# Inverse norms of q and k: a maximum and a power of -0.5 on GpSimd in place of guard, logarithm, exponential and three Newton operations

## The chip, the cores and the metric

The kernel runs on all 8 cores of one Trainium2 chip, each core on its own 256 tokens of width 128. The metric is the device time of one launch in microseconds, that of the slowest core. The engines are called TensorE (PE in the profile, with PEld for its weight loads), VectorE (DVE), ScalarE (ACT), GpSimd (POOL) and SyncE (SP, which issues the DMAs).

## What is computed

The program is a chain of four levels over a residual stream. Levels 1 and 2 each hold a stack of local-attention layers, 2 layers with 8 heads and windows of 64 tokens, and 6 layers with 16 heads and windows of 32. One layer is, cut to what matters here:

```python
def l2norm(t):
    return t / jnp.maximum(jnp.linalg.norm(t, axis=-1, keepdims=True), 1e-12)

def layer(x, ...):
    h = shift_token(x)
    q, k, v = jnp.split(h @ wqkv, 3, axis=-1)          # heads of 64
    q, k = l2norm(q) * qs, l2norm(k) * ks
    q, k = rotary_xpos(q, k)
    o = local_attention(q, k, v)                       # softmax(8 q k^T + mask) v
    x = x + o @ wo
    h = layer_norm(shift_token(x)) @ w1 + b1
    a, g = jnp.split(h, 2, axis=-1)
    return x + (a * gelu(g)) @ w2 + b2
```

The inverse norm of a head's row of 64 numbers is one number: per token and unit of 8 heads there are 8 for q and 8 for k.

## The kernel before

`local_stack` (line 500) runs one stack. The 256 tokens lie in two tiles of 128, and a stage s is one tile of one layer, so there are S = 2 x depth stages: 4 in the first stack and 12 in the second. The heads go in units u of 8: one unit a stage in the first stack, two, called a and b, in the second. So there are 28 units in all. Beside the first stack the delta rule of level 1 runs in the same engines' queues, beside the second a causal attention.

The order of the work is written out by hand. `TWO_UNITS` (line 421) and `ONE_UNIT` (line 460) are lists of ticks; in each tick every engine has a list of tasks in the order in which its queue gets them. `a` and `b` are the units of the present stage, `pa` and `pb` those of the stage before, and `p` the stage before, whose output projection, layer norm and MLP run while the units of the present stage are made. `run` (line 644) issues them. The engines meet through semaphores alone, and each engine takes its queue strictly in order.

What a unit's q and k go through, with the line numbers that the profile shows:

- TensorE projects into one of two PSUM banks that are used in turn (L687, one 512-column product, recorded as two). The bank of q is free for v once q has been rotated.
- ScalarE squares it (L869), VectorE multiplies it with cosine and sine tables (`rotate`, L1033 and L1037), and GpSimd adds the two halves (`add`, L965).
- `norms` on VectorE sums the squares of each head (L1048) into `ss` and guards the sum from below by 1e-24 (L1050).
- `unit_scale` on ScalarE makes a first inverse root in `rn`: logarithm (L879) and exponential of -0.5 times it (L881).
- `refine` on VectorE does one Newton step in three operations: two of `newton_step` (L188, L190) and one that leaves -2 times the inverse norm in `rn` (L1056).
- `unit` multiplies the rotated q or k by the inverse norms (L974), on GpSimd; in the first stack unit_q is on VectorE.
- TensorE transposes the result (L677), ScalarE keeps it (L896 for q, L904 for k), and the scores follow. As q and k each carry a factor of -2, `exps` scales by 8/4.

Of the stage before, around it: the output projection (L754), the residual (`after_attention`, L1088), centring (L761), its square on ScalarE (L935), the variance (L767), `norm_scale` on ScalarE (L939, L941), `gain` on VectorE (L1094), `norm_rough` on GpSimd (L982), and `norm` on VectorE (L188, L190, L1103, L1106), whose last two write hn. The gate product (L774) waits for hn; up, gelu, hidden and down follow, and `after_mlp` (L1120) adds to the stream, on which the next stage's projections wait.

Of the kernel before, what the change touches and what calls it, by code (L numbers as in the profile page):

```python
# [23 lines left out]
P = 128  # L24
# [37 lines left out]
class Stage:  # L62
# [20 lines left out]
    def sem(self, name):  # L83
        if name not in self.sems:
            self.sems[name] = self.ctx.enter_context(self.nc.semaphore(f"{self.tag}_{name}"))
        return self.sems[name]
# [107 lines left out]

REFINED = 3

# [213 lines left out]
def paced(first, rate, until, later):  # L410

    def ended(tick):
# [9 lines left out]
    {"tensor": "weigh:pa q:a probs:pb k:a weigh:pb turn_out:pa",  # L422
     "scalar": "square_q:a exps:pb square_k:a keep_out:pa keep_v:a square_q:b unit_scale:a",
     "vector": "rotate_q:a rotate_k:a",
     "gpsimd": "add_k:a add_q:a unit_q:a"},
    {"tensor": "",
     "scalar": "keep_out:pb",
     "vector": "normal:pb norms_q:a norms_k:a rotate_q:b refine:a norms_k:b",
     "gpsimd": "add_q:b"},
# [8 lines left out]
    {"tensor": "turn_k:a var:p",  # L438
     "scalar": "unit_scale:b keep_k:a norm_scale:p",
     "vector": "norms_q:b gain:p",  # L440
     "gpsimd": ""},
    {"tensor": "",
     "scalar": "",
     "vector": "refine:b norm:p",
     "gpsimd": "unit_q:b norm_rough:p"},
    {"tensor": "",
# [18 lines left out]
    {"tensor": "",  # L465
     "scalar": "unit_scale:a",
     "vector": "norms_q:a",
     "gpsimd": "add_q:a add_k:a"},
    {"tensor": "v:a out:p",
     "scalar": "keep_v:a",  # L470
     "vector": "rotate_k:a refine:a after_attention:p unit_q:a",
     "gpsimd": "unit_k:a norm_rough:p"},
    {"tensor": "centre:p turn_q:a var:p",
# [26 lines left out]
def local_stack(core, level, depth, heads, window, side):  # L500
# [66 lines left out]
    with Stage(core) as st:  # L567
# [36 lines left out]
        norm_step = st.sb("norm_step", [P, P])  # L604
        rn_step = st.sb("rn_step", [P, 16])
        hn = st.sb("hn", [P, P])
# [257 lines left out]
        def scalar(act):  # L864
            def square(u, kind):
                if u >= 1:
                    act.wait_ge(sem(("q_summed", "k_summed")[kind]), u)
                act.wait_ge(sem(("q", "k")[kind]), u + 1)
                act.activation(sq[:, kind, :], wide_bank(("q", "k")[kind], u),  # L869
                               ACT.Square).then_inc(sem(("q_squared", "k_squared")[kind]), 1)  # L870

            def unit_scale(u):

                act.wait_ge(sem("q_guarded"), u + 1)
                act.wait_ge(sem("k_guarded"), u + 1)
                if u >= 2:
                    act.wait_ge(sem("q_unit"), u - 1)
                    act.wait_ge(sem("k_unit"), u - 1)
                act.activation(rn[:, u % 2, :], ss[:, u % 2, :], ACT.Ln, scale=float(2 ** 20)).then_inc(sem("ln"), 1)  # L879
                act.wait_ge(sem("ln"), u + 1)  # L880
                act.activation(rn[:, u % 2, :], rn[:, u % 2, :], ACT.Exp, scale=-0.5,  # L881
                               bias=core.c["small"][:, 3:4]).then_inc(sem("unit_scale"), 1)

            def exps(u, i):
                act.wait_ge(sem("turned"), turn(("probs", "probs2")[i], u))
                if u >= 2:
                    act.wait_ge(sem("weighed"), u - 1)

                act.activation(prT[:, u % 2, cols(i, BANK)], psum[:, TURN, :], ACT.Exp,  # L889
                               scale=8.0 / 4.0).then_inc(sem("turn_kept"), 1)  # L890

# [57 lines left out]
            def table_set(name):  # L949
# [6 lines left out]
            return run(act, "scalar", {  # L956
                "square_q": lambda u: square(u, 0), "square_k": lambda u: square(u, 1), "unit_scale": unit_scale,
                "exps": lambda u: exps(u, 0), "exps2": lambda u: exps(u, 1), "keep_q": keep_q, "keep_k": keep_k,
# [3 lines left out]
        def add(engine, u, kind):  # L962
# [3 lines left out]
                                 ALU.add).then_inc(sem(("q_sum", "k_sum")[kind]), 1)  # L966

        def unit(engine, u, kind):

            engine.wait_ge(sem("refined"), REFINED * (u + 1))  # L970
            engine.wait_ge(sem(("q_sum", "k_sum")[kind]), u + 1)
            if u >= 2:
                engine.wait_ge(sem("turned"), turn(("turn_q", "turn_k")[kind], u - 2))
            engine.tensor_tensor(qn[:, kind, u % 2, :].rearrange("p (h d) -> p h d", h=8),  # L974
                                 cs[:, kind, u % 3, :].rearrange("p (h d) -> p h d", h=8),
                                 over(rn[:, u % 2, 8 * kind:8 * kind + 8], [1, 8], [0, DH]),
                                 ALU.mult).then_inc(sem(("q_unit", "k_unit")[kind]), 1)
# [6 lines left out]
        def rotary_work(engine):  # L984

            return {"norm_rough": lambda s: norm_rough(engine, s),
                    "add_q": lambda u: add(engine, u, 0), "add_k": lambda u: add(engine, u, 1),
                    "unit_q": lambda u: unit(engine, u, 0), "unit_k": lambda u: unit(engine, u, 1)}

        def gpsimd(pool):  # L990
            pool.memset(kT[:, :, :, 0:W], 0.0).then_inc(sem("k_pad"), 1)
            pool.memset(va[:, :, :].rearrange("p r (h d) -> p r h d", d=DH + 1)[:, :, :, DH:], 1.0).then_inc(sem("v_ones"), 1)
            pool.wait_ge(*norm_first["done"])
            return run(pool, "gpsimd", rotary_work(pool))

        def vector(dve):
# [44 lines left out]
            def norms(u, kind):  # L1041

                summed, guarded = (sem(("q_", "k_")[kind] + name) for name in ("summed", "guarded"))
                at = ss[:, u % 2, 8 * kind:8 * kind + 8]
                dve.wait_ge(sem(("q_squared", "k_squared")[kind]), u + 1)
                if u >= 2:
                    dve.wait_ge(sem("refined"), REFINED * (u - 1))
                dve.tensor_reduce(at, sq[:, kind, :].rearrange("p (h d) -> p h d", h=8), AX.X, ALU.add).then_inc(summed, 1)  # L1048
                dve.wait_ge(summed, u + 1)
                dve.tensor_scalar(at, at, 1e-24, None, ALU.max).then_inc(guarded, 1)  # L1050

            def refine(u):

                dve.wait_ge(sem("unit_scale"), u + 1)
                newton_step(dve, rn[:, u % 2, :], ss[:, u % 2, :], 0.0, rn_step[:, :], sem("refined"), REFINED * u)
                dve.scalar_tensor_tensor(rn[:, u % 2, :], rn_step[:, :], -3.0, rn[:, u % 2, :], ALU.add,  # L1056
                                         ALU.mult).then_inc(sem("refined"), 1)

# [76 lines left out]
            for layer in range(min(2, depth)):  # L1135
                tables(layer)
            work = {"rotate_q": lambda u: rotate(u, 0), "rotate_k": lambda u: rotate(u, 1),
                    "norms_q": lambda u: norms(u, 0), "norms_k": lambda u: norms(u, 1), "refine": refine,
                    "less_top": less_top, "normal": normal, "after_attention": after_attention, "gain": gain, "norm": norm,
# [1572 lines left out]
```

## Time and profile before

| what | us |
|---|---|
| median of 3 runs (634.11 to 635.92) | 634.49 |
| span of the profiled execution, slowest core (core 3) | 633.2 |
| spans of the other cores | 621.6 to 631.5 |
| TensorE busy (weight loads 343.4 beside it) | 497.2 |
| VectorE busy | 441.0 |
| ScalarE busy | 303.3 |
| GpSimd busy | 191.1 |

The profile gives the span from the first to the last instruction of its slowest core; the runs' time includes what lies around it, and the profiled execution's span stands 1.3 us below the median of the runs. The granted TensorE clock was 0.90 in the mean on that core and between 0.89 and 0.92 on all. Busy time is summed over instructions, and an instruction that is held inside the engine counts as busy.

### The profile page before, as it was taken

What the parts mean: (1) busy time and instruction counts of PE and PEld (TensorE: products, weight loads), DVE (VectorE), ACT (ScalarE), POOL (GpSimd) and SP (SyncE); (2) the same over time, 40 slices, a digit from 0 to 9 for tenths busy, and PEclk for the clock granted to TensorE, in tenths of its full rate; (3) what the DMA queues carried; (4) which work ended last, traced back from release to release, by engine and by line L of the source; (5) the groups of instructions that cost most, each with busy time, mean ns of one, the idle gap of its engine ahead of it and who ended that gap; (6) DMA issues with size and microseconds to landing.
All of it is one profiled execution on the core that took longest, in us unless ns stands there. A gap on an engine that the chain in (4) does not pass through costs nothing. (4 is left out here: it accounts for less than half of the span.)

```text
span 633.2 us, 14742 instructions; the slowest of 8 cores (621.6 to 633.2 us)
## 1 busy us (share of the span) xinstructions
PE 497.2 (79%) x5794; PEld 343.4 (54%) x5794; DVE 441.0 (70%) x964; ACT 303.3 (48%) x627; POOL 191.1 (30%) x180
## 2 busy tenths in 40 slices
PE   4795477877535798898898898989989756699996
PEld 3694254655421556556566564565555542367774
DVE  3756557866464476988988979878879636856773
ACT  3442222543522355655666566666676432353432
POOL 1440313212002432614424325235244105602230
PEclk9998668978967588999999999999999876799998
DMA  8803400000034500151133024015011007057700
GB/s 237 265 7 69 163 2 18 1 9 18 2 53 147 184 23 16 27 183 34 26 124 93 15 67 163 15 27 201 4 26 28 9 1 199 21 196 229 220 2 8
DMA packets 29267, 49.58 MB, mean 78 GB/s; under 512 B 4752, under 2 KB 22032, under 8 KB 28304
## 3 DMA queue, kind: packets, MB, share of 16 engines
q1 hardware_dynamic: 28928, 48.52, 25.3%
q8 instruction: 46, 0.75, 0.5%
q14 instruction: 21, 0.17, 0.1%
q10 hardware_dynamic: 272, 0.13, 0.1%
HBM read 35.82 MB, written 6.42 MB: 67 GB/s over the span
## 5 line engine op out<-in xcount | busy, mean ns | idle before, releaser
L965 POOL TENSOR_TENSOR s_cs<-s_cs,s_sn 128x512 f32<-128x512 f32 x56 | 70.5, 1268 | 197.9 <-DVE s_sn L1037 197.9
L687 PE MATMUL psum<-s_wqkv,s_ya 128*128 128x512 f32 x168 | 95.1, 664 | 30.1 <-DMA s_wqkv<-in_l_wqkv 16.1
L974 POOL TENSOR_TENSOR s_qn<-s_cs,s_rn 128x512 f32<-128x512 f32 x52 | 54.6, 1051 | 47.6 <-DVE s_rn L1056 47.5
L869 ACT ACTIVATE s_sq<-psum 128x512 f32<-128x512 f32 x56 | 33.3, 595 | 57.4 <-PE psum L687 57.0
L687 PEld LDWEIGHTS psum<-s_wqkv,s_ya 128*128 128x128 f32 x168 | 27.7, 203 | 59.7 <-DVE s_sn L1037 35.1
L1033 DVE TENSOR_TENSOR s_cs<-psum,s_tab 128x512 f32<-128x512 f32 x56 | 38.4, 686 | 20.9 <-ACT s_sq L869 20.7
L677 PE MATMUL psum<-pack_first,s_qn 128*128 128x128 f32 x224 | 39.4, 304 | 11.8 <-DVE s_qn L974 6.5
L919 ACT ACTIVATE s_va<-psum 64x256 f32<-64x256 f32 x96 | 36.3, 378 | 12.6 <-PE psum L687 11.6
L951 ACT ACT_TABLE_LOAD x32 | 41.1, 1283 | 0.6
L1048 DVE TENSOR_REDUCE s_ss<-s_sq 128x8 f32<-128x512 f32 x56 | 37.9, 677 | 0.7 <-ACT s_sq L869 0.4
L1037 DVE TENSOR_TENSOR s_sn<-psum,s_tab 128x512 f32<-128x512 f32 x56 | 38.0, 678 | 0.0
L677 PEld LDWEIGHTS psum<-pack_first,s_qn 128*128 128x128 f32 x224 | 27.5, 153 | 18.1 <-DVE s_qn L974 7.9
L1907 POOL TENSOR_TENSOR s_expert_weights_low<-s_expert_weights,s_expert_weights_high 128x512 fp32r<-128x512 f32 (+1 forms) x17 | 25.8, 1536 | 35.4 <-ACT s_expert_weights_high L1901 35.4
L1050 DVE TENSOR_SCALAR s_ss<-s_ss 128x8 f32<-128x8 f32 x56 | 32.3, 577 | 1.9
L754 PEld LDWEIGHTS psum<-s_oT,s_wo 128*128 128x128 f32 x224 | 28.2, 196 | 8.8 <-issue 7.0
L2206 PE MATMUL psum<-s_rS,s_qv 128*128 128x384 f32 x64 | 27.0, 520 | 7.3 <-DVE s_raw L2463 5.4
L2414 POOL TENSOR_TENSOR s_sp<-s_sp,s_mx 128x1024 f32<-128x1024 f32 x8 | 15.1, 1894 | 54.5 <-DVE s_mx L2440 54.5
L774 PE MATMUL psum<-s_hn,s_w 128*128 128x128 f32 x96 | 16.3, 311 | 18.8 <-DVE s_hn L1106 18.8
L1939 PE MATMUL psum<-s_expert_x_high,s_expert_weights_low 128*128 128x256 f32 x84 | 30.1, 358 | 0.4 <-DVE s_expert_hid L2036 0.4
L904 ACT ACTIVATE s_kT<-psum 128x512 f32<-128x512 f32 x28 | 16.5, 590 | 28.3 <-PE psum L677 28.3
L738 PEld LDWEIGHTS psum<-s_vb,s_prT 64*32 64x32 f32 (+1 forms) x832 | 21.0, 111 | 16.3 <-ACT s_prT L889 14.3
L754 PE MATMUL psum<-s_oT,s_wo 128*128 128x128 f32 x224 | 28.6, 281 | 1.4 <-ACT s_oT L930 1.4
(395 smaller groups left out, 1216.0 us busy)
## 6 DMA issues: line engine op xcount, KB each, us to landing
s_wqkv<-in_l_wqkv SPq DMA_DIRECT2D x6, 1536.0 KB, 8.9
rel_d<-s_raw SPq DMA_DIRECT2D x8, 768.0 KB, 4.0
s_vb<-s_va SPq DMA_DIRECT2D x72, 65.0 KB, 2.0
s_rel<-rel_d SPq DMA_DIRECT2D x8, 512.0 KB, 5.2
s_w<-in_l_w SPq DMA_DIRECT2D x8, 384.0 KB, 8.5
s_wo<-in_l_wo SPq DMA_DIRECT2D x6, 512.0 KB, 8.6
s_expert_weights<-in_l_wg SPq DMA_DIRECT2D x8, 192.0 KB, 5.7
s_expert_weights<-in_l_wu SPq DMA_DIRECT2D x8, 192.0 KB, 5.7
```

The costliest lines, as they stand in the source:

```text
L677: mm = pe.transpose(psum[:, TURN, cols(j, P)], src(j), ident[:, :])
L687: pe.matmul(wide_bank(kind, u), ya[:, tile(s)], wqkv[:, (s // 2) % 2, cols(i * U + g, BANK)], start=True, stop=True).then_inc(sem(done), 1)
L754: mm = pe.matmul(narrow_product, wo[:, (s // 2) % 2, i, :], oT[:, s % 2, i, :], start=(i == 0), stop=(i == 4 * U - 1), skip_group_check=True)
L869: act.activation(sq[:, kind, :], wide_bank(("q", "k")[kind], u), ACT.Square).then_inc(sem(("q_squared", "k_squared")[kind]), 1)
L919: last = act.activation(va[DH * e:DH * e + DH, r, :].rearrange("p (c j d) -> p c j d", c=2, j=4)[:, c, :, 0:DH], src[DH * c:DH * c + DH, : ...
L951: return lambda s: act.preload_act_table_set(name)
L965: engine.tensor_tensor(cs[:, kind, u % 3, :], cs[:, kind, u % 3, :], sn[:, kind, u % 2, :], ALU.add).then_inc(sem(("q_sum", "k_sum")[kind] ...
L974: engine.tensor_tensor(qn[:, kind, u % 2, :].rearrange("p (h d) -> p h d", h=8), cs[:, kind, u % 3, :].rearrange("p (h d) -> p h d", h=8), ...
L1033: dve.tensor_tensor(cs[:, kind, u % 3, :].rearrange("p (h d) -> p h d", h=8), x, over(tab[:, layer % 2, t, 2 * kind, :], [0, 8], [1, DH]), ...
L1037: dve.tensor_tensor(y.rearrange("p h (f d) -> p h f d", f=2), swapped, over(tab[:, layer % 2, t, 2 * kind + 1, :], [0, 8], [hd, 2], [1, hd ...
L1048: dve.tensor_reduce(at, sq[:, kind, :].rearrange("p (h d) -> p h d", h=8), AX.X, ALU.add).then_inc(summed, 1)
L1050: dve.tensor_scalar(at, at, 1e-24, None, ALU.max).then_inc(guarded, 1)
```

## The change

`norms` keeps only the sum. `unit_scale` moves to GpSimd and makes the inverse norm in two operations: the maximum with 1e-24, and a power with exponent -0.5, which is read from a one-column tile that a memset fills at the start of the stack. `refine` is gone, and nothing is left of a Newton step for q and k. As `rn` now holds the inverse norm without the factor -2, the scale in `exps` is 8. In GpSimd's queue `unit_scale` stands right ahead of the unit_q of its unit in the second stack, and ahead of unit_k in the first.

```diff
-     "scalar": "square_q:a exps:pb square_k:a keep_out:pa keep_v:a square_q:b unit_scale:a",
+     "scalar": "square_q:a exps:pb square_k:a keep_out:pa keep_v:a square_q:b",
      "vector": "rotate_q:a rotate_k:a",
-     "gpsimd": "add_k:a add_q:a unit_q:a"},
+     "gpsimd": "add_k:a add_q:a unit_scale:a unit_q:a"},
...
-     "vector": "normal:pb norms_q:a norms_k:a rotate_q:b refine:a norms_k:b",
+     "vector": "normal:pb norms_q:a norms_k:a rotate_q:b norms_k:b",
...
-     "scalar": "unit_scale:b keep_k:a norm_scale:p",
+     "scalar": "keep_k:a norm_scale:p",
...
-     "vector": "refine:b norm:p",
-     "gpsimd": "unit_q:b norm_rough:p"},
+     "vector": "norm:p",
+     "gpsimd": "unit_scale:b unit_q:b norm_rough:p"},
...
-     "scalar": "unit_scale:a",
+     "scalar": "",
...
-     "vector": "rotate_k:a refine:a after_attention:p unit_q:a",
-     "gpsimd": "unit_k:a norm_rough:p"},
+     "vector": "rotate_k:a after_attention:p unit_q:a",
+     "gpsimd": "unit_scale:a unit_k:a norm_rough:p"},
...
                act.activation(prT[:, u % 2, cols(i, BANK)], psum[:, TURN, :], ACT.Exp,
-                               scale=8.0 / 4.0).then_inc(sem("turn_kept"), 1)
+                               scale=8.0).then_inc(sem("turn_kept"), 1)
...
+        def unit_scale(engine, u):
+
+            engine.wait_ge(sem("q_summed"), u + 1)
+            engine.wait_ge(sem("k_summed"), u + 1)
+            if u == 0:
+                engine.wait_ge(sem("minus_half"), 1)
+            if u >= 2:
+                engine.wait_ge(sem("q_unit"), u - 1)
+                engine.wait_ge(sem("k_unit"), u - 1)
+            engine.tensor_scalar(rn[:, u % 2, :], ss[:, u % 2, :], 1e-24, None, ALU.max).then_inc(sem("guarded"), 1)
+            engine.wait_ge(sem("guarded"), u + 1)
+            engine.tensor_tensor(rn[:, u % 2, :], rn[:, u % 2, :], over(minus_half[:, :], [0, 16]),
+                                 ALU.pow).then_inc(sem("unit_scale"), 1)
...
         def unit(engine, u, kind):
 
-            engine.wait_ge(sem("refined"), REFINED * (u + 1))
+            engine.wait_ge(sem("unit_scale"), u + 1)
...
         def gpsimd(pool):
+            pool.memset(minus_half[:, :], -0.5).then_inc(sem("minus_half"), 1)
...
                 if u >= 2:
-                    dve.wait_ge(sem("refined"), REFINED * (u - 1))
+                    dve.wait_ge(sem("guarded"), u - 1)
                 dve.tensor_reduce(at, sq[:, kind, :].rearrange("p (h d) -> p h d", h=8), AX.X, ALU.add).then_inc(summed, 1)
-                dve.wait_ge(summed, u + 1)
-                dve.tensor_scalar(at, at, 1e-24, None, ALU.max).then_inc(guarded, 1)
```

The old `unit_scale` on ScalarE and `refine` on VectorE are removed with it.

## Rows read from the trace of the kernel before

**Rows 1.** Busy time by stretch: start:end, length, each engine's busy us, clock, DMA.

```profile
188.00:500.00 312.00, 266.86 (x4083) 170.60 (x4084) 247.42 (x523) 184.17 (x393) 114.55 (x110) 0.94 0.23 73
```

**Rows 2.** Waits from 200 to 490 us: who, for whom: total us, times, longest.

```profile
POOL s_qn L974 <- DVE s_rn L1056: 45.2, 23, 2.7
PEld psum L687 <- DVE s_sn L1037: 31.2, 24, 2.7
```

**Rows 3.** Groups from 180 to 500 us: busy us, mean ns, idle before.

```profile
L1050 DVE TENSOR_SCALAR s_ss<-s_ss 128x8 f32<-128x8 f32 x48 | 29.1, 605 | 1.7
...
L881 ACT ACTIVATE s_rn<-s_rn,pack_first 128x16 f32<-128x16 f32 x24 | 7.4, 308 | 0.8
...
L879 ACT ACTIVATE s_rn<-s_ss 128x16 f32<-128x16 f32 x24 | 5.2, 216 | 19.3 <-DVE s_ss L1050 19.3
...
L188 DVE TENSOR_TENSOR s_rn_step<-s_rn 128x16 f32<-128x16 f32 x24 | 4.5, 187 | 3.3 <-ACT s_rn L881 3.3
...
L1056 DVE SCALAR_TENSOR_TENSOR s_rn<-s_rn_step,s_rn 128x16 f32<-128x16 f32 x24 | 4.2, 175 | 0.8
```

**Rows 4.** Timeline of VectorE in one stage: start us, length us, what.

```profile
374.12 0.72 DVE L1120 SCALAR_TENSOR_TENSOR s_ya<-psum,s_cols,s_ym 64x128 f32<-64x128 f32 x2 [1.10 <-PE psum L790]
...
381.98 1.13 DVE L1050 TENSOR_SCALAR s_ss<-s_ss 128x8 f32<-128x8 f32 x1
383.02 0.67 DVE L1048 TENSOR_REDUCE s_ss<-s_sq 128x8 f32<-128x512 f32 x1
...
383.91 0.69 DVE L1033 TENSOR_TENSOR s_cs<-psum,s_tab 128x512 f32<-128x512 f32 x1
...
388.20 0.58 DVE L1088 TENSOR_TENSOR s_ym<-s_ya,psum 64x128 f32<-64x128 f32 x2 [0.16 <-PE psum L754]
...
392.02 0.78 DVE L188 TENSOR_TENSOR s_norm_step<-s_rstd 128x128 f32<-128x128 f32 x1 [0.49 <-ACT s_rstd L941]
...
393.21 1.04 DVE L1103 SCALAR_TENSOR_TENSOR s_hn<-s_norm_step,s_rough 128x128 f32<-128x128 f32 x1
...
398.97 0.72 DVE L1120 SCALAR_TENSOR_TENSOR s_ya<-psum,s_cols,s_ym 64x128 f32<-64x128 f32 x2 [1.09 <-PE psum L790]
```

**Rows 5.** Timeline of ScalarE in the same stage.

```profile
382.35 0.60 ACT L869 ACTIVATE s_sq<-psum 128x512 f32<-128x512 f32 x1
...
390.34 0.22 ACT L879 ACTIVATE s_rn<-s_ss 128x16 f32<-128x16 f32 x1 [0.70 <-DVE s_ss L1050]
...
391.28 0.36 ACT L939 ACTIVATE s_rstd<-psum,pack_first 128x128 f32<-128x128 f32 x1
```

**Rows 6.** Timeline of GpSimd in the same stage.

```profile
380.59 2.49 POOL L965 TENSOR_TENSOR s_cs<-s_cs,s_sn 128x512 f32<-128x512 f32 x2 [11.33 <-DVE s_sn L1037]
385.77 1.04 POOL L974 TENSOR_TENSOR s_qn<-s_cs,s_rn 128x512 f32<-128x512 f32 x1 [2.70 <-DVE s_rn L1056]
...
391.60 1.04 POOL L974 TENSOR_TENSOR s_qn<-s_cs,s_rn 128x512 f32<-128x512 f32 x1 [1.32 <-DVE s_rn L1056]
392.60 0.50 POOL L982 TENSOR_TENSOR s_rough<-s_gained,s_rstd 128x128 f32<-128x128 f32 x1
393.07 1.04 POOL L974 TENSOR_TENSOR s_qn<-s_cs,s_rn 128x512 f32<-128x512 f32 x1
```

**Rows 7.** Timeline of TensorE in the same stage.

```profile
385.25 1.13 PE L687 MATMUL psum<-s_wqkv,s_ya 128*128 128x512 f32 x2 [0.84 <-DVE s_sn L1037]
...
394.63 0.94 PE L774 MATMUL psum<-s_hn,s_w 128*128 128x128 f32 x6 [1.28 <-DVE s_hn L1106]
```

**Rows 8.** Timeline of VectorE in a stage of the first stack.

```profile
126.96 1.26 DVE L190 SCALAR_TENSOR_TENSOR s_rn_step<-s_ss,s_rn_step 128x16 f32<-128x16 f32 x1
```

**Rows 9.** Groups of GpSimd over the span, by shape.

```profile
L965 POOL TENSOR_TENSOR s_cs<-s_cs,s_sn 128x512 f32<-128x512 f32 x56 | 70.5, 1268 | 197.9 <-DVE s_sn L1037 197.9
...
L982 POOL TENSOR_TENSOR s_rough<-s_gained,s_rstd 128x128 f32<-128x128 f32 x16 | 7.9, 496 | 47.0 <-ACT s_rstd L941 41.6 <-DVE s_gained L1094 5.3
```

**Rows 10.** The guard's line alone: count, shortest, median and longest ns, first and last start.

```profile
L1050 DVE TENSOR_SCALAR s_ss<-s_ss x56: 170/518/1141, 69.8 to 489.7; 128x8 f32<-128x8 f32 x56
```

More of the change, by code:

```diff
@@ L191, in newton_step @@
     dve.wait_ge(done, first + 2)
-REFINED = 3
 def layernorm(core, st, name, src, dst, eps, banks, gain=None, bias=None, room=None):
@@ L604, in local_stack @@
         norm_step = st.sb("norm_step", [P, P])
-        rn_step = st.sb("rn_step", [P, 16])
+        minus_half = st.sb("minus_half", [P, 1])
         hn = st.sb("hn", [P, P])
@@ L870, in square @@
                                ACT.Square).then_inc(sem(("q_squared", "k_squared")[kind]), 1)
[L872 to L882, printed above, removed]
             def exps(u, i):
@@ L956, in scalar @@
             return run(act, "scalar", {
-                "square_q": lambda u: square(u, 0), "square_k": lambda u: square(u, 1), "unit_scale": unit_scale,
+                "square_q": lambda u: square(u, 0), "square_k": lambda u: square(u, 1),
                 "exps": lambda u: exps(u, 0), "exps2": lambda u: exps(u, 1), "keep_q": keep_q, "keep_k": keep_k,
@@ L984, in rotary_work @@
         def rotary_work(engine):
-            return {"norm_rough": lambda s: norm_rough(engine, s),
+            return {"norm_rough": lambda s: norm_rough(engine, s), "unit_scale": lambda u: unit_scale(engine, u),
                     "add_q": lambda u: add(engine, u, 0), "add_k": lambda u: add(engine, u, 1),
@@ L1041, in norms @@
             def norms(u, kind):
-                summed, guarded = (sem(("q_", "k_")[kind] + name) for name in ("summed", "guarded"))
+                summed = sem(("q_", "k_")[kind] + "summed")
                 at = ss[:, u % 2, 8 * kind:8 * kind + 8]
@@ L1046, in norms @@
                 if u >= 2:
-                    dve.wait_ge(sem("refined"), REFINED * (u - 1))
+                    dve.wait_ge(sem("guarded"), u - 1)
                 dve.tensor_reduce(at, sq[:, kind, :].rearrange("p (h d) -> p h d", h=8), AX.X, ALU.add).then_inc(summed, 1)
-                dve.wait_ge(summed, u + 1)
-                dve.tensor_scalar(at, at, 1e-24, None, ALU.max).then_inc(guarded, 1)
[L1052 to L1057, printed above, removed]
             def bank_scores():
@@ L1137, in vector @@
             work = {"rotate_q": lambda u: rotate(u, 0), "rotate_k": lambda u: rotate(u, 1),
-                    "norms_q": lambda u: norms(u, 0), "norms_k": lambda u: norms(u, 1), "refine": refine,
+                    "norms_q": lambda u: norms(u, 0), "norms_k": lambda u: norms(u, 1),
                     "less_top": less_top, "normal": normal, "after_attention": after_attention, "gain": gain, "norm": norm,
```

## The prediction, made before the change was run

> **What bounds the kernel now.** I read the busy time by stretch first. The six layers of the second stack lie between 188 and 500 us; no engine is full there: TensorE is busy for 267 us of 312, VectorE 247, ScalarE 184, GpSimd 115 [rows 1]. So a chain that passes from engine to engine sets the time. The list of waits says where it crosses the rotary work: matrix loads for the next projection wait 31.2 us for the rotation on VectorE, and GpSimd waits 45.2 us for refined inverse norms [rows 2]. VectorE's groups give the weight of what the change touches: 48 guards at 605 ns, and 24 each of three Newton operations, of which the first took 187 ns and the last 175 [rows 3].
>
> Then I followed one stage of that stack in order of time. A stage lasts 24.85 us, from the residual addition at 374.12 to the one at 398.97 [rows 4]; stages s = 1 to 11, that is 11 of them, have both units a and b and the MLP of the stage before. Its chain: GpSimd adds the two rotated halves of unit a at 380.59; VectorE runs from the guard at 381.98 through k's reduction at 383.02 to the rotation of q:b at 383.91, which ends at about 385.12, and the projection of v:b starts on it at 385.25 [rows 4, 7]. The output projection and the residual at 388.20 follow, then centring, variance, ScalarE's norm_scale at 391.28, VectorE's norm from 392.02, and the gate product at 394.63, which starts 1.28 us after its engine went idle, for hn [rows 4, 5, 7]. From there gelu, down and the next residual follow in order.
>
> Two things stretch that chain. The guard of q:a took 1.13 us, where the shortest of its kind took 0.17, and it ends when GpSimd's two additions end (380.59 + 2.49 = 383.08) [rows 4, 6, 10]. And hn's L1103 took 1.04 us, ending at 394.25, just behind the last GpSimd multiplication (393.07 + 1.04 = 394.11), unit_k:b [rows 4, 6]. The trace thus shows a VectorE operation that has to outlast a GpSimd one. The Trainium skill (SBUF — State Buffer, Who interferes with whom) says that a VectorE instruction with two SBUF inputs is blocked by a GpSimd instruction that reads SBUF, for all of it. For L1103 the sum below keeps this hold; were there none, hn would come some 0.9 us earlier in each stage and the gain would be about 10 us larger.
>
> **Removed from VectorE.** Per stage four guards and six Newton operations: in the second stack 29.1 us of guards, and 4.5 + 4.2 us for two of the three Newton groups, the third lying between them with a similar size, so about 42 us [rows 3]. Only part is on the chain. Between the reductions of q:a and k:a the guard costs 383.02 - 381.98 = 1.04 us, and behind k:a's reduction some 0.2 more. q:b's rotation can't move by all of it: its square on ScalarE runs from 382.35 to 382.95 [rows 5], so it starts near 382.97 instead of 383.91. The gain there is 0.9 us; v:b, the output projection, the residual and centring inherit some 0.85 (TensorE's k:b product stands ahead of v:b). The Newton operations and the guard of k:b lie behind q:b's rotation and beside the output projection; I cost their removal at nothing, under its cover, and the cover stays.
>
> **Removed from ScalarE.** Ln and Exp, 5.2 + 7.4 us in that stack [rows 3]. The second pair of a stage counts: it stands at 390.34, where it waits for the guard of q:b, ahead of keep_k:a and norm_scale, which starts at 391.28 [rows 5]. With both gone and the variance 0.85 us earlier, norm_scale comes near 389.8, 1.5 us earlier. Its result is late no more; the next to be late is GpSimd.
>
> **Added to GpSimd.** Per unit one maximum M and one power X, on 16 columns, in its queue ahead of unit_q. The queue has one order, so everything behind pays: unit_q, add_q:b, unit_k:a, add_k:b, the second M and X, unit_q:b, norm_rough, unit_k:b. The memset of the constant is one small instruction at the start of each stack, beside weight loads: nothing. M is bounded by 0.17 us, the guard's shortest time on VectorE [rows 10], and by 0.27: two-input operations here took 1268 ns for 512 columns and 496 for 128, which is 2.0 ns a column on 0.24 us, so 0.27 at 16 [rows 9]. I take 0.25 with its semaphore.
>
> X has no row. From below: a power priced as an addition, 0.27 us. In the middle: ScalarE's logarithm and exponential took 0.216 + 0.308 = 0.524 us for the same columns [rows 3], and for 512 columns GpSimd took 1.27 against ScalarE's 0.60, 2.1 times [rows 5, 9]; 0.524 x 2.1 = 1.1 us. From above: double the whole 512-column addition, that is 64 additions' work for each of 16 columns, 2.5 us; no row excludes more. A power is a logarithm and an exponential, so I take the middle, **1.1 us**. The Trainium skill (GPSIMD Engine Reference, Engine selection) advises VectorE for elementwise work, as GpSimd is about twice as slow on two-input operations. Were the power only such an operation, the skill's factor on VectorE's 0.17 us would make an estimate of 0.35 us, near the cheap rival's time; no row here shows it for a power.
>
> **The new chain.** GpSimd, from the end of its two additions: 383.08, then 2 (M + X), and four multiplications at 1.04, two additions at 1.27 and norm_rough at 0.50 [rows 6, 9], 7.2 us in all. That ends unit_k:b at 383.08 + 0.5 + 7.2 + 2X = 390.8 + 2X, against 394.11 now: even at X = 1.66, and 1.1 us earlier at X = 1.1. No wait breaks it there: k:b's square ends near 385.0 on ScalarE; a reduction of 0.67 and a rotation of 1.3 behind it end near 387.0, ahead of the addition for k:b; the residual from 387.35 takes 0.6 and q:b's reduction 0.7 more, to 388.65, ahead of the second maximum. turn_q:a and turn_k:a need their units by about 387.1 and 388.5; they stand ready at 385.5 and 387.8. So 11 stages x 1.13 = 12.4 us.
>
> In the first stack there are four units, each unit_q being on VectorE. In one stage a Newton operation took 1.26 us, where its like takes 0.18 [rows 3, 8]: it stood under GpSimd's addition for k. VectorE loses both guards and the three operations, but unit_q waits for the power behind that addition, and the delta rule sets its own pace beside it. From 0 to 1.8 us a stage; I take 0.4, 1.6 us. Sum: **14 us**.
>
> All rows come from the profiled execution, whose span is 633.2 us on the slowest core; the median of the runs is 634.49, 1.3 us above, so the execution is an ordinary one. The sum goes off the median: 634.5 - 14 = **620.5 us**. A change under 0.3% (1.9 us) can't be told from none.
>
> **Rivals.**
> 1. The forecast, X from 0.8 to 1.5: 612 to 630 us. Chance 0.38.
> 2. A cheap power, X near 0.27. Then GpSimd waits for q:b's reduction (388.65), unit_k:b ends at 391.75, and TensorE's own queue ahead of the gate product begins to count: 2.3 us a stage at best, 25 us, and up to 5 in the first stack: 604 to 612. For it: only 16 columns. Against: nothing in the trace makes a transcendental as cheap as an addition. Chance 0.22.
> 3. Slower: GpSimd becomes the bound. The idle time that covers it, 2.70 us ahead of unit_q:a and 1.32 ahead of unit_q:b [rows 6], is used up; from X = 1.66 on each further 1 us costs 2 us a stage, 22 us in all and some 4 in the first stack. At 2.5 us: 11 x 1.7 + 3 = 22 us, 656. For it: GpSimd is the slower engine and its queue holds norm_rough and both units. Against: it is busy only 37% of the stretch. Chance 0.32.
> 4. No change: X within 0.1 us of 1.66, or v:b and hn merely wait for something else in their place. 633 to 636. Chance 0.08.
>
> **Numbers.** The likeliest case gives 620.5. The range runs from 607 to 656: it leaves out the fastest corner (0.05) and powers beyond 2.5 us (0.15). Faster is cases 1 and 2, 0.60; same 0.08; slower 0.32.
>
> **What would show it.** In the profile after: a power on GpSimd of about 1.1 us, 28 times; no guards, so k:a's reduction straight behind q:a's; norm_scale some 1.5 us earlier against the residual, and L1103 still ending with unit_k:b; stages near 23.7 us. Wrong would be: a power outside 0.8 to 1.5; norm_rough the last to arrive at VectorE by far; or stage lengths unchanged although the power is short, which would say that TensorE's queue or the next transposes hold the stage.

## The result: slower by 9.5%, and the profile after

The changed kernel took 694.07 us in the median of 4 runs (690.62 to 699.22), the kernel before 634.42 beside it; the ratio is 1.095, with a 95% interval from 1.091 to 1.099. The forecast was 620.5 us with a range of 607 to 656, so both the sign and the range missed. The profiled execution has a span of 692.1 us on its slowest core. In some executions of the runs below one die ran at a lower clock than the other; all ratios leave these out, and where a median contains them, the ratio is the number to read.

The page of the kernel after, its first section. Against the table of before, VectorE lost 52 us of busy time, ScalarE 12, and GpSimd gained 89; the span grew by 59.

```profile
PE 527.0 (76%) x5794; PEld 368.6 (53%) x5794; DVE 389.1 (56%) x824; ACT 291.8 (42%) x571; POOL 280.1 (40%) x238
```

The second stack by stretch, as in [rows 1], now from 188 to 560 us. VectorE is busy for 212 of 372 us, GpSimd for 190, and the granted TensorE clock is 0.83 where it was 0.94.

```profile
188.00:560.00 372.00, 298.83 (x4099) 196.07 (x4098) 211.79 (x425) 176.63 (x349) 190.10 (x161) 0.83 0.20 62
```

The costliest groups on GpSimd, by shape. The first line is the answer to the largest question: the power took 2.92 us for 16 columns, 28 times. The maximum took the 0.25 that was assumed. Addition, multiplication and norm_rough take about what they took before [rows 6, 9].

```profile
L966 POOL TENSOR_TENSOR s_rn<-s_rn,s_minus_half 128x16 f32<-128x16 f32 x28 | 81.9, 2924 | 2.3
L952 POOL TENSOR_TENSOR s_cs<-s_cs,s_sn 128x512 f32<-128x512 f32 x56 | 70.5, 1268 | 213.5 <-DVE s_sn L1039 213.5
L975 POOL TENSOR_TENSOR s_qn<-s_cs,s_rn 128x512 f32<-128x512 f32 x52 | 56.2, 1081 | 2.2
...
L983 POOL TENSOR_TENSOR s_rough<-s_gained,s_rstd 128x128 f32<-128x128 f32 x16 | 7.5, 467 | 44.2 <-ACT s_rstd L928 40.9 <-DVE s_gained L1087 3.4
L964 POOL TENSOR_SCALAR s_rn<-s_ss 128x16 f32<-128x16 f32 x28 | 7.0, 252 | 0.1
```

GpSimd's timeline in one stage of the second stack, which answers to [rows 6]; it is the stage just ahead of that one in the program's order. No wait for another engine is left between the additions and the last multiplication. From the end of the two additions (391.59) to the end of unit_k:b (405.15) it is 13.56 us; before it was 11.03.

```profile
389.09 2.50 POOL L952 TENSOR_TENSOR s_cs<-s_cs,s_sn 128x512 f32<-128x512 f32 x2 [14.33 <-DVE s_sn L1039]
391.56 0.25 POOL L964 TENSOR_SCALAR s_rn<-s_ss 128x16 f32<-128x16 f32 x1
391.89 2.92 POOL L966 TENSOR_TENSOR s_rn<-s_rn,s_minus_half 128x16 f32<-128x16 f32 x1
394.90 1.04 POOL L975 TENSOR_TENSOR s_qn<-s_cs,s_rn 128x512 f32<-128x512 f32 x1
...
399.69 2.92 POOL L966 TENSOR_TENSOR s_rn<-s_rn,s_minus_half 128x16 f32<-128x16 f32 x1
402.70 1.04 POOL L975 TENSOR_TENSOR s_qn<-s_cs,s_rn 128x512 f32<-128x512 f32 x1
403.70 0.46 POOL L983 TENSOR_TENSOR s_rough<-s_gained,s_rstd 128x128 f32<-128x128 f32 x1
404.11 1.04 POOL L975 TENSOR_TENSOR s_qn<-s_cs,s_rn 128x512 f32<-128x512 f32 x1
```

VectorE's timeline in the same stage, which answers to [rows 4]. The two reductions now stand back to back (1.27 us for both at 389.77), as forecast. But L1096, the old L1103, waits 3.04 us for norm_rough, and the stage lasts 411.39 - 382.23 = 29.16 us, where the same one took 25.25 before (348.87 to 374.12).

```profile
382.23 0.72 DVE L1113 SCALAR_TENSOR_TENSOR s_ya<-psum,s_cols,s_ym 64x128 f32<-64x128 f32 x2 [2.26 <-PE psum L789]
...
389.77 1.27 DVE L1050 TENSOR_REDUCE s_ss<-s_sq 128x8 f32<-128x512 f32 x2
...
400.55 0.29 DVE L188 TENSOR_TENSOR s_norm_step<-s_rstd 128x128 f32<-128x128 f32 x1 [2.72 <-ACT s_rstd L928]
...
404.27 1.04 DVE L1096 SCALAR_TENSOR_TENSOR s_hn<-s_norm_step,s_rough 128x128 f32<-128x128 f32 x1 [3.04 <-POOL s_rough L983]
...
411.39 0.71 DVE L1113 SCALAR_TENSOR_TENSOR s_ya<-psum,s_cols,s_ym 64x128 f32<-64x128 f32 x2 [1.35 <-PE psum L789]
```

TensorE's timeline there, which answers to [rows 7], and the stretch behind it. The transposes of k:a wait 1.35 us for unit_k:a, the engine does nothing from 397.2 to 398.2, and then the granted clock is 0.51 in the mean, the lower of its two levels (1.2 GHz), for 10.4 us. The six gate products took 1.65 us instead of 0.94. From hn to the next residual it is 5.76 us (405.63 to 411.39), before it was 4.39 (from 394.58, where hn's last operation ended, to 398.97).

```profile
398.22 1.06 PE L676 MATMUL psum<-pack_first,s_qn 128*128 128x128 f32 x4 [1.35 <-POOL s_qn L975]
...
405.68 1.65 PE L773 MATMUL psum<-s_hn,s_w 128*128 128x128 f32 x6 [0.77 <-DVE s_hn L1099]
```

```profile
398.20:408.60 10.40, 9.61 (x93) 6.44 (x94) 3.25 (x6) 4.03 (x7) 6.79 (x6) 0.51 0.04 9
```

How long the clock stays low differs from stage to stage. The rows below are a stage of the kernel before, the one just shown, and a later one of the changed kernel. In each of the ten stages behind the first residual of the second stack the changed kernel has one such stretch, of 3.4 to 10.4 us, and the stage shown has the longest; the kernel before has one in the last of these stages alone. The length of a single wait does not decide it: before, the wait of 1.28 us ahead of the gate product [rows 7] was followed by no fall. Here the wait of 1.35 us came behind two others, of 0.65 and 0.50, and TensorE was busy for 2.37 of the 4.2 us up to 398.2. What decides between the two cases is not shown.

```profile
374.12:398.97 24.85, 22.34 (x355) 13.88 (x358) 20.30 (x42) 16.55 (x36) 9.50 (x9) 1.00 0.39 138
```

```profile
382.23:411.39 29.16, 25.05 (x354) 16.38 (x352) 18.12 (x36) 14.66 (x29) 15.74 (x13) 0.82 0.06 15
...
471.03:499.95 28.92, 24.40 (x357) 15.55 (x357) 16.35 (x33) 15.74 (x31) 15.72 (x13) 0.94 0.36 118
```

The timelines cut each of these ten stages in three: from the residual to the end of the two additions of unit a on GpSimd, from there to the end of unit_k:b, and from there to the next residual. The means, in us:

| kernel | to the end of the two additions | to the end of unit_k:b | to the next residual | stage |
|---|---|---|---|---|
| before | 9.17 | 11.03 | 5.03 | 25.22 |
| changed | 9.07 | 13.56 | 7.02 | 29.64 |

So of the 4.42 us that a stage got longer, 2.53 lie in GpSimd's chain and 1.99 behind it, where TensorE works at the lower clock; the first part got 0.10 shorter.

Where the 59 us lie, by the residuals (L1120 before, L1113 after): the last one of the first stack comes 9.7 us later (179.32 and 189.01); the first of the second stack another 5.2 later; the ten stages behind it took 252.2 us before and 296.4 after, which is 44.2. The rest of the program takes as long as before. In the first stack VectorE's unit_q waits for the power, and TensorE's transposes for unit_q (20.3 us, where it was 7.9 before); these are two lines of the list of waits of the kernel after:

```profile
PEld psum L676 <- DVE s_qn L975: 20.3, 4, 7.9
...
DVE s_qn L975 <- POOL s_rn L966: 16.0, 4, 4.7
```

### The profile page after: what moved, and what is told of

Its sections match the earlier page's. It is cut to its first block and busy times, and to the rows that moved or that the text cites. A ratio compares the mean times of both kernels' runs of the same rounds, so it can differ in the third digit from the quotient of the medians.

```text
span 692.1 us, 14606 instructions; the slowest of 8 cores (681.1 to 692.1 us)
## 1 busy us (share of the span) xinstructions
PE 527.0 (76%) x5794; PEld 368.6 (53%) x5794; DVE 389.1 (56%) x824; ACT 291.8 (42%) x571; POOL 280.1 (40%) x238
## 5 line engine op out<-in xcount | busy, mean ns | idle before, releaser
L676 PE MATMUL psum<-pack_first,s_qn 128*128 128x128 f32 x224 | 48.9, 357 | 65.8 <-POOL s_qn L975 45.0
L966 POOL TENSOR_TENSOR s_rn<-s_rn,s_minus_half 128x16 f32<-128x16 f32 x28 | 81.9, 2924 | 2.3
L676 PEld LDWEIGHTS psum<-pack_first,s_qn 128*128 128x128 f32 x224 | 33.4, 181 | 76.3 <-POOL s_qn L975 53.8
L975 POOL TENSOR_TENSOR s_qn<-s_cs,s_rn 128x512 f32<-128x512 f32 x52 | 56.2, 1081 | 2.2
L883 ACT ACTIVATE s_qT<-psum 128x512 f32<-128x512 f32 x28 | 16.7, 597 | 69.7 <-PE psum L676 69.7
L773 PE MATMUL psum<-s_hn,s_w 128*128 128x128 f32 x96 | 24.2, 419 | 15.7 <-DVE s_hn L1099 15.7
L1096 DVE SCALAR_TENSOR_TENSOR s_hn<-s_norm_step,s_rough 128x128 f32<-128x128 f32 x16 | 13.3, 830 | 37.6 <-POOL s_rough L983 37.5
L716 PE MATMUL psum<-s_kT,s_qT 64*32 64x64 f32 (+1 forms) x1664 | 31.5, 280 | 0.5 <-ACT s_kT L891 0.5
```

The costliest lines, as they stand in the source:

```text
L676: mm = pe.transpose(psum[:, TURN, cols(j, P)], src(j), ident[:, :])
L966: engine.tensor_tensor(rn[:, u % 2, :], rn[:, u % 2, :], over(minus_half[:, :], [0, 16]), ALU.pow).then_inc(sem("unit_scale"), 1)
```

## The experiments

Mean stage lengths below are those of the same ten stages of the second stack. The first three put something else in the power's place to set X, the time between the maximum and unit_q.

### A multiplication in the power's place

```diff
             engine.tensor_tensor(rn[:, u % 2, :], rn[:, u % 2, :], over(minus_half[:, :], [0, 16]),
-                                 ALU.pow).then_inc(sem("unit_scale"), 1)
+                                 ALU.mult).then_inc(sem("unit_scale"), 1)
```

> The changed kernel with a multiplication in the power's place (the result is no inverse norm; the maximum, the queue order and all waits stay). Theory A, the price of the power is the whole cause: the operation takes about 0.27 us, GpSimd's chain from the end of its two additions to the end of unit_k:b falls from 13.6 to about 8.5 to 9 us, stages of the second stack from 29.6 to about 23 us, time 604 to 614 us. Rival B, the place in GpSimd's queue and the lost ScalarE path cost by themselves, whatever the power takes: stages at 25 us or more, time 630 us or more.

This kernel leaves the inverse norm out. It took 601.95 us, just under the band that was expected; ratio 0.950 (0.943 to 0.957), and 23.08 us a stage. The group's row: shortest, median and longest of the operation, in ns.

```profile
L966 POOL TENSOR_TENSOR s_rn<-s_rn,s_minus_half x28: 215/215/217, 75.0 to 459.7; 128x16 f32<-128x16 f32 x28
```

So one operation code on 16 columns is worth 92 us. With a short operation in the same place and order the kernel is faster than before; rival B falls. That is not to say that the place costs nothing: against the best kernel below, which makes the inverse norm on ScalarE (ratio 0.937), this one is slower by 0.013 of the ratio, some 8 us, none of it in the ten stages (23.07 and 23.08).

### X at about 0.9 and at about 2.5 us

```diff
-            engine.tensor_tensor(rn[:, u % 2, :], rn[:, u % 2, :], over(minus_half[:, :], [0, 16]),
-                                 ALU.pow).then_inc(sem("unit_scale"), 1)
+            engine.tensor_tensor(rn[:, u % 2, :], rn[:, u % 2, :], over(minus_half[:, :], [0, 16]), ALU.mult)
+            for i in range(1):
+                if 1 * u + i:
+                    engine.wait_ge(sem("padded"), 1 * u + i)
+                last = engine.tensor_tensor(padding[:, :], over(minus_half[:, :], [0, 295]), over(minus_half[:, :], [0, 295]),
+                                            ALU.add).then_inc(sem("padded"), 1)
...
-            engine.wait_ge(sem("unit_scale"), u + 1)
+            engine.wait_ge(sem("padded"), 1 * (u + 1))
```

These are the lines of the first of the two kernels; the second has 2 in place of the 1 of loop and count, and 550 in place of 295. Both leave the power out, as the run above did.

> As the one before, with an addition of 295 columns behind the multiplication, so that the pair takes about 1.1 us, what the prediction took for the power. Theory A (the working of the prediction is right and only the price was wrong): stages near 23.9 us, time 616 to 624 us. Rival B: 632 us or more. Rival C (each us on GpSimd costs more than 2 us a stage well below 1.66 us too): 625 to 632 us.

The profiled run took 618.91 us, the median is 619.61, with 633.92 for the kernel before; no interval is given for this pair. Stages are at 23.55 us, of which GpSimd's chain (the second part of the table above) has 9.52. The padding took 676 ns, so with the multiplication and its gaps X was 0.92 (363.77 to 364.69 in one stage), not the 1.1 that was meant.

```profile
L971 POOL TENSOR_TENSOR s_padding<-s_minus_half 128x295 f32<-128x295 f32 x28 | 18.9, 676 | 0.0
```

> Multiplication and two additions of 550 columns, in all about 2.9 us, as long as the power. Theory A, only the time in the queue counts: 690 to 698 us, stages near 29.6 us, TensorE's granted clock near 0.85. Rival D, the power does something more than last (it holds VectorE through the shared side of the memory, or loads code): at least 10 us faster than the changed kernel, 680 us or less.

679.36 us, ratio 1.070 (1.065 to 1.075), stages at 28.33 us. That looks like rival D, but this padding was too short as well. GpSimd's timeline in one stage: from the start of the multiplication to unit_q it is 2.54 us, where the power and its gap took 3.01 (391.89 to 394.90 above).

```profile
384.66 0.22 POOL L967 TENSOR_TENSOR s_rn<-s_rn,s_minus_half 128x16 f32<-128x16 f32 x1
384.84 2.28 POOL L971 TENSOR_TENSOR s_padding<-s_minus_half 128x550 f32<-128x550 f32 x2
387.20 1.04 POOL L980 TENSOR_TENSOR s_qn<-s_cs,s_rn 128x512 f32<-128x512 f32 x1
```

Between X = 0.92 and 2.54 a stage grows by 4.78 us for 1.62, 2.95 us per us, and a stage with the power is 1.31 us longer for another 0.47. That is steeper than the 2 us per us that two powers a stage give. The three parts of the stage say why. The chain goes from 9.52 to 12.61 to 13.56 us, 1.9 and then 2.0 per us of X, as two operations of a stage must give. The rest stands behind unit_k:b: 4.96, 6.65 and 7.02 us, with the clock at 0.86 in the mean of the run at X = 2.54. So the power costs its time in the queue as plain operations do, and D is not needed. In one thing the padding is no copy of the power: it holds VectorE (L188 took 0.96 us in the median, beside the power 0.29), but L1101 waits for norm_rough behind it anyway.

### TensorE kept busy where it waits

```diff
-                if turn(kind, u) > 1:
+                if turn(kind, u) > 1 and kind not in ("turn_q", "turn_k"):
...
+            def warm(kind, u, count):
+                if turn(kind, u) > 1:
+                    pe.wait_ge(sem("turn_kept"), turn(kind, u) - 1)
+                if U == 2 and u % 2 == 0:
+                    for i in range(count):
+                        pe.matmul(psum[:, TURN, cols(i % 4, P)], ident[:, :], ident[:, :], start=True, stop=True,
+                                  skip_group_check=True)
+
             def turn_q(u):
+                warm("turn_q", u, 4)
...
             def turn_k(u):
+                warm("turn_k", u, 10)
```

> The changed kernel, with TensorE kept busy where it waits for unit_q:a and unit_k:a of the second stack: 4 and 10 products of 128x128 of the identity, into the bank that the transposes then overwrite. Theory F, part of the loss is TensorE's clock: the change lets the engine idle at turn_k:a, the granted clock falls to 0.5 for some 10 us of a stage, and everything behind hn takes 1.4 us longer. With the engine busy the clock stays near 1.0 there, stages fall from 29.6 to 28 to 28.6 us and the time to 676 to 686 us. Rival: the slow stretch is not on the path; 692 us or more, as products are added and nothing is gained.

670.79 us, below the band that was expected; ratio 1.053 (1.048 to 1.057), stages at 27.66. The windows row of the second stack: the clock is 0.95.

```profile
188.00:533.00 345.00, 297.70 (x4350) 206.69 (x4350) 208.82 (x424) 173.95 (x343) 190.19 (x161) 0.95 0.23 67
```

With 14 products more in each stage, and powers as long as ever, the kernel gained 4.2 points of the ratio, some 27 us; 2.0 us a stage lie in these ten stages. The three parts of a stage are 9.07, 13.56 and 5.03 us: the chain is as long as in the changed kernel, and the part behind it is back at the 5.03 of the kernel before. So the slow stretch is on the path, and it is the second term of the loss.

> The kernel before with the same 4 and 10 products of the identity ahead of turn_q:a and turn_k:a that gave 24 us to the changed kernel. Theory F: they gain only where the clock had fallen; before, the second stack ran at 0.94, so there is little to win and TensorE's queue gets longer: 633 to 645 us. Rival: they help in any kernel, 620 us or less.

The same edit in the kernel before: 653.6 us, ratio 1.029 (1.022 to 1.036), above the expected band, stages at 26.92. Where the clock had hardly fallen, the products only make the queue longer, by 1.7 us a stage. They are a probe and not a remedy.

### The change in the second stack alone

```diff
-     "scalar": "",
+     "scalar": "unit_scale:a",
...
-     "vector": "rotate_k:a after_attention:p unit_q:a",
-     "gpsimd": "unit_scale:a unit_k:a norm_rough:p"},
+     "vector": "rotate_k:a refine:a after_attention:p unit_q:a",
+     "gpsimd": "unit_k:a norm_rough:p"},
```

The lines are set against the changed kernel. Guard, logarithm, exponential and Newton step come back for the first stack, beside the new `unit_scale` for the second.

> The change in the second stack alone; the first keeps guard, logarithm, exponential and Newton step as in the kernel before. From the two traces the first stack's end moved by 9.7 us, of which 6.6 ahead of the first residual. Theory A: 682 to 686 us, the whole of the 9.7 us given back and nothing else changed. Rival: the first stack's delay is made up by the later weight loads, 690 us or more.

686.37 us; ratio 1.079 (1.076 to 1.082), which on 634.4 is 684 us. The first stack thus holds some 10 us of the loss by the ratios, and 8.0 by the traces: the first residual of the second stack comes at 255.25, where it was 263.24, and the ten stages take what they took (296.48 us).

### The guard and the Newton step, each alone

These three take parts off the kernel before, with nothing put on GpSimd.

```diff
-                act.wait_ge(sem("q_guarded"), u + 1)
-                act.wait_ge(sem("k_guarded"), u + 1)
+                act.wait_ge(sem("q_summed"), u + 1)
+                act.wait_ge(sem("k_summed"), u + 1)
...
-                act.activation(rn[:, u % 2, :], ss[:, u % 2, :], ACT.Ln, scale=float(2 ** 20)).then_inc(sem("ln"), 1)
+                act.activation(rn[:, u % 2, :], ss[:, u % 2, :], ACT.Ln, scale=float(2 ** 20),
+                               bias=core.c["small"][:, 1:2]).then_inc(sem("ln"), 1)
...
-                dve.wait_ge(summed, u + 1)
-                dve.tensor_scalar(at, at, 1e-24, None, ALU.max).then_inc(guarded, 1)
```

> The kernel before, with the guard alone taken off VectorE: the floor goes into the logarithm as a bias of 1e-6 (against 2^20 times the sum of squares). Newton step, logarithm and exponential stay where they were. Theory A, the guard held under GpSimd's additions is about 0.9 us of each of 11 stages of the second stack: 622 to 627 us. Rival E, only GpSimd's and ScalarE's part of the change could ever gain, VectorE's guard is under cover: 633 to 636 us.

Ratio 0.959 (0.952 to 0.967, from two executions), which is 608 us, and 23.60 us a stage: 1.6 a stage and 26 us in all, more than twice what theory A expected. GpSimd's timeline in one stage shows where the rest comes from. Its idle time ahead of unit_q:a fell from 2.70 to 1.77 and ahead of unit_q:b from 1.32 to 0.60 [rows 6]: both guard pairs were on the path, and not the first alone.

```profile
362.68 1.04 POOL L975 TENSOR_TENSOR s_qn<-s_cs,s_rn 128x512 f32<-128x512 f32 x1 [1.77 <-DVE s_rn L1055]
...
367.79 1.04 POOL L975 TENSOR_TENSOR s_qn<-s_cs,s_rn 128x512 f32<-128x512 f32 x1 [0.60 <-DVE s_rn L1055]
```

The next one asks whether the guard was dear in itself. It puts a maximum over one element in the guard's place, so it leaves the floor of 1e-24 out.

```diff
-                dve.tensor_scalar(at, at, 1e-24, None, ALU.max).then_inc(guarded, 1)
+                dve.tensor_reduce(at, at.rearrange("p (h d) -> p h d", d=1), AX.X, ALU.max).then_inc(guarded, 1)
```

> The kernel before with each guard replaced by a maximum over one element on VectorE (a reduction of 128x8 to 128x8, so that the floor of 1e-24 is left out), in the same place with the same semaphores. Theory J, the guard cost as much as it did since a GpSimd addition held it: the reduction takes 0.15 to 0.2 us all 56 times, and the time is near that of the kernel without guards, 608 to 616 us. Rival K, any operation in that place waits as long (for its input or its semaphore): mean over 500 ns again and 631 to 637 us.

614.17 us, ratio 0.967 (0.965 to 0.970), 24.08 us a stage. The line's own row, against 170/518/1141 in [rows 10]:

```profile
L1050 DVE TENSOR_REDUCE s_ss<-s_ss x56: 160/161/163, 71.0 to 468.8; 128x8 f32<-128x8 f32 x56
```

Same place, same input, same semaphores, and never over 0.163 us: what cost 21 us was the form of the instruction. That it was held by GpSimd, the timelines of the kernel before show, in the stage of [rows 4]. The guard of 381.98 ends 0.03 us behind GpSimd's two additions (383.08), the one of 386.33 ends at 386.85, 0.04 behind unit_q:a (386.81), the one of 389.54 at 390.31, 0.03 behind an addition (390.28). The one of 383.73 had nothing of GpSimd beside it and took 0.17.

```profile
383.73 0.17 DVE L1050 TENSOR_SCALAR s_ss<-s_ss 128x8 f32<-128x8 f32 x1
...
386.33 0.52 DVE L1050 TENSOR_SCALAR s_ss<-s_ss 128x8 f32<-128x8 f32 x1
...
389.54 0.77 DVE L1050 TENSOR_SCALAR s_ss<-s_ss 128x8 f32<-128x8 f32 x1
```

```profile
389.01 1.27 POOL L965 TENSOR_TENSOR s_cs<-s_cs,s_sn 128x512 f32<-128x512 f32 x1
```

The Trainium skill (SBUF — State Buffer, Who interferes with whom) names exactly this pair: tensor_scalar can take the interface that is shared with GpSimd, and tensor_reduce never does on trn2. The trace agrees.

```diff
-     "vector": "normal:pb norms_q:a norms_k:a rotate_q:b refine:a norms_k:b",
+     "vector": "normal:pb norms_q:a norms_k:a rotate_q:b norms_k:b",
...
-                               scale=8.0 / 4.0).then_inc(sem("turn_kept"), 1)
+                               scale=8.0).then_inc(sem("turn_kept"), 1)
...
-            engine.wait_ge(sem("refined"), REFINED * (u + 1))
+            engine.wait_ge(sem("unit_scale"), u + 1)
```

The other `refine` tasks are taken out of the lists in the same way.

> The kernel before with its guards, but without the three Newton operations (scale 8 in exps). Without guards the Newton step cost 11 to 12 us. Theory L, it is on the path with guards too, GpSimd's multiplication waiting for it: 620 to 626 us. Rival M, with the guards in place the Newton step is under cover: 632 to 636 us.

614.95 us, ratio 0.967 (0.964 to 0.971), 24.32 us a stage. The Newton step alone, 0.55 us of VectorE in a unit, was worth 20 us, which puts the time below the expected band; rival M falls. Only 9 of the 20 lie in the ten stages. Another 5 came by the end of the first stack (174.18 against 179.32), and the rest before the first residual of the second.

> The kernel before without the guard, as in the run above, and also without the three Newton operations on VectorE (the inverse norm is what logarithm and exponential give; the scale in exps is 8). Theory G, the saving on VectorE is the guard's alone and the Newton step is under cover: within 3 us of the kernel without the guard, 604 to 611 us. Rival H: the three operations, 0.55 us a unit, stand on the path as well, in the second stack 11 x 0.5 us: 598 to 603 us.

Both edits together: 596.08 us, below the band of rival H, ratio 0.937 (0.934 to 0.940), 23.07 us a stage. The Newton step is thus worth 0.022 of the ratio, 14 us, without the guards too, and theory G falls. This is the fastest version of all: it keeps the work on ScalarE, where Ln and Exp take 0.5 us, and leaves the Newton refinement of q's and k's norms out, so these are as exact as logarithm and exponential make them. It floors the sum through the bias, by about 1e-12 (1e-6 / 2^20) in place of 1e-24. A power on VectorE or ScalarE was not measured. GpSimd's timeline: 0.47 us between the additions and unit_q:a, where it was 2.70.

```profile
357.18 1.04 POOL L975 TENSOR_TENSOR s_qn<-s_cs,s_rn 128x512 f32<-128x512 f32 x1 [0.47 <-ACT s_rn L882]
```

### The power in two halves

```diff
-            engine.tensor_tensor(rn[:, u % 2, :], rn[:, u % 2, :], over(minus_half[:, :], [0, 16]),
+            engine.tensor_tensor(rn[:, u % 2, 0:8], rn[:, u % 2, 0:8], over(minus_half[:, :], [0, 8]),
                                  ALU.pow).then_inc(sem("unit_scale"), 1)
+
+        def power_k(engine, u):
+            engine.tensor_tensor(rn[:, u % 2, 8:16], rn[:, u % 2, 8:16], over(minus_half[:, :], [0, 8]),
+                                 ALU.pow).then_inc(sem("power_k"), 1)
...
-            engine.wait_ge(sem("unit_scale"), u + 1)
+            engine.wait_ge(sem(("unit_scale", "power_k")[kind]), u + 1)
```

`power_k` stands right ahead of unit_k in GpSimd's queue, and so behind norm_rough for unit b.

> The changed kernel with the power cut in two: 8 columns for q ahead of unit_q, 8 columns for k ahead of unit_k (and with it norm_rough is ahead of k:b's power). Theory A with a price per column of 0.17 us and some 0.2 us fixed: each power 1.5 us, unit_q and hn come 1.4 us earlier, but unit_k:a and everything behind it as late as before; L1096 then stands under the power of k:b, so hn gains little: 685 to 696 us. Rival: the price is mostly fixed, each power near 2.9 us, and the time is 740 us or more.

668.92 us, ratio 1.053 (1.044 to 1.061), 27.38 us a stage, better than expected by 16 us. The halves took 1.66 and 1.64 us. From two lengths, then, a column of the power costs some (2.924 - 1.663) / 8 = 0.158 us and the instruction 0.40, an estimate: the price is in the columns. The expected hold did not come. In this timeline of one stage, of all engines, the power of k:b starts at 363.06 and L1101, with two inputs in the same memory, runs through inside it in 0.29 us. It did so in all 11 stages that have both, 0.14 to 0.16 us behind the power's start:

```profile
363.06 1.63 POOL L971 TENSOR_TENSOR s_rn<-s_rn,s_minus_half 128x8 f32<-128x8 f32 x1
363.21 0.29 DVE L1101 SCALAR_TENSOR_TENSOR s_hn<-s_norm_step,s_rough 128x128 f32<-128x128 f32 x1 [1.73 <-POOL s_rough L988]
```

L188 of the changed kernel shows the same (0.29 us at 400.55, inside the power of 399.69, and so in 11 stages, 0.44 to 0.86 us behind its start), while L1096 at 404.27 stood 1.04 us under a multiplication.

## Why the prediction was wrong, step by step

**What bounds the kernel.** Right for the changed kernel: a chain through GpSimd's queue to hn. The formula for the end of unit_k:b, 390.8 + 2X against 394.11, holds. At the power's 2.92 us it gives +2.53 us, and the trace shows 13.56 - 11.03 = 2.53. That it fits to the hundredth is luck: from the maximum to unit_q it took 3.31 us with the gaps (391.59 to 394.90), where the formula has 0.25 + 2.92 = 3.17, and the other operations took 6.94 in place of 7.2. At X = 0.92 it gives stages of 23.7 us, measured 23.55; at the multiplication's 0.22 the cap of 2.3 us a stage holds, measured 2.1.

**The price of the power: the step that failed.** The prediction took 1.1 us, from ScalarE's logarithm and exponential times the ratio of the two engines, and 2.5 as the upper end, from twice an addition. Measured: 2.92. The ratio of two engines, 2.1, came from an addition on one and a square on the other and was carried over to another operation; for the power it is 2.92 / 0.524 = 5.6. And the upper end was a choice, since "no row excludes more", as the text itself said. The rival with the right sign, GpSimd as the bound, had a chance of 0.32, and its own rule (22 us of the second stack and 4 of the first per us above 1.66) gives 634.5 + 1.26 x 26 = 667 us at the true price. The measured 694 is 27 us more.

**TensorE's clock: a term that was not in the sum.** The prediction priced waits at their length. In the changed kernel each stage has a stretch of 3.4 to 10.4 us at the lower clock, around and behind hn, and what stands behind unit_k:b took 7.02 us in place of 5.03. Keeping the engine busy gave back these 2.0 us a stage, some 22 of the 27 us, and left 27.66 - 25.22 = 2.44 us a stage, which is the chain's 2.53 less the 0.10 of the first part.

**The first stack.** Forecast as 1.6 us of gain, or some 5 of loss at this X. Measured 9.7 of loss, since unit_q on VectorE, the residual behind it and TensorE's transposes all wait for the power; 8 to 10 us by the run that left this stack alone. The three terms, 11 x 2.5, 11 x 2.0 and 9.7, sum to 59 us, against the measured change of 59.6; the eleventh stage is counted like the ten that were measured.

**Removed from VectorE and ScalarE.** The text said the Newton operations could go at nothing. That was wrong as a statement about the kernel before: alone they are worth 20 us, and the guards 26. For the forecast it did no harm, since the sum did not go by these savings but by GpSimd's chain, from which the waits for guard and Newton step drop out anyway. What it missed is the better change: the kernel without guard and Newton step, with nothing put on GpSimd, is 40 us faster than the kernel before.

**norm_scale.** It should have come 1.5 us earlier against the residual. It came 0.43 later in the stages shown (399.82 - 382.23 = 17.59 us, before 391.28 - 374.12 = 17.16), since the variance stands behind the transposes of k:a in TensorE's queue, and these waited for unit_k:a. It cost nothing, as norm_rough, behind the power, was later still.

**The hold on L1103.** It stayed, under unit_k:b as the sum assumed (1.04 us at 404.27).

## What to carry to other kernels

Price an operation that no row shows from a run of it alone, before its place in a queue is worked out: here one opcode on 16 columns moved the kernel by 92 us. When VectorE shows a small instruction whose mean is three times its shortest, look for GpSimd beside it and try another form of the same instruction, or fold it into one that is there already, before the work is moved; the form that was quick here left the floor out, and the fold raised it. And when a change makes TensorE wait, look at the granted clock of the stretch behind the wait; here it cost 2.0 us a stage beside the 2.5 of the queue.

## What the runs showed of the hardware

- A power on GpSimd took 2.92 us for 128x16 and 1.66 for 128x8, a multiplication of 128x16 took 0.215.
- A guard of 128x8 by tensor_scalar took 0.17 to 1.14 us on VectorE, depending on what GpSimd did; a tensor_reduce in its place took 0.16 each time.
- Not every GpSimd operation holds VectorE for its whole length. Operations with two SBUF inputs ran in their shortest time, 0.29 us, inside a power in all 33 cases (22 of L188 and 11 of L1101, in two runs), and waited for the end of a 512-column multiplication. The Trainium skill (SBUF — State Buffer, 🔬 SBUF: two separate sides) says that the first to start holds the pair for the whole instruction; for the power the measurement differs, and decides. Whether the power had read its few columns before, and given the interface back, was not tried.
- A wait of TensorE of 1.35 us, behind two of 0.65 and 0.50, was followed by 10.4 us at a mean granted clock of 0.51, while the engine was busy for 9.6 of them. A wait of 1.28 us in the kernel before was followed by a clock of 1.00.
